# First stage of a one-core transformer kernel: normalisation by ScalarE, ternary weights made from PSUM, attention weights split in the stage

**Profiler page.** One profiled execution on the slowest core, in us unless ns is written; L12 is line 12 of the kernel. 1 busy time (PEld: TensorE's weight loads), 2 busy tenths in 40 slices (PEclk: granted clock), 3 DMA queues, 4 the chain that ended last, 5 costly groups with the idle time before them and its releaser, 6 DMA issues.

```text
span 1074.3 us, 42245 instructions
## 1 busy us (share of the span) xinstructions
PE 1014.4 (94%) x19150; PEld 917.1 (85%) x19150; DVE 652.4 (61%) x1315; ACT 469.4 (44%) x875; POOL 129.4 (12%) x114
## 2 busy tenths in 40 slices
PE   5798689998999999999999999999999999899998
PEld 4677568888989999998999899989999998788997
DVE  6999798776244554653564465446546546757783
ACT  4222476663334334443443343343344334546663
POOL 2316173212000000000000000000000000112130
PEclk8999899999999999999999999999999999999999
DMA  9200140001333422432342333324323333200101
GB/s 296 52 1 0 69 167 2 0 1 79 107 93 101 130 93 84 138 102 81 119 122 82 101 109 112 102 80 125 98 82 127 114 121 101 85 27 31 40 30 50
DMA packets 60685, 92.71 MB, mean 86 GB/s; under 512 B 7008, under 2 KB 50400, under 8 KB 59488
## 3 DMA queue, kind: packets, MB, share of 16 engines
q1 hardware_dynamic: 60512, 90.07, 26.4%
HBM read 48.63 MB, written 41.42 MB: 84 GB/s over the span
## 4 chain that ended last, share of the span: by engine, by line
PE 72%; issue 1%; DVE 1%; ACT 1%; POOL 0%; POOLq 0%
PE bank L213 7%; PE bank L214 6%; PE bank L215 6%; PE bank L1087 6%; PE bank L1113 5%; PE bank L1098 5%; PE bank L1147 4%; PE bank L1135 3%; PE bank L1124 3%; PE bank L1077 3%; PE bank L1148 3%; PE bank L1149 3%; PE bank L1163 3%; PE bank L1181 3%; PE bank L1182 3%; PE bank L1078 3%
## 5 line engine op out<-in xcount | busy, mean ns | idle before, releaser
L1505 DVE STREAM_TRANSPOSE k<-kt 128x512 f32<-128x512 f32 x64 | 43.4, 697 | 109.4 <-ACT kt L1364 58.8
L1369 ACT COPY qt<-bank 128x512 f32<-128x512 f32 x64 | 37.5, 587 | 154.1 <-PE bank L215 154.1
L1526 DVE TENSOR_TENSOR state_s<-bank,state_s 128x256 f32<-128x256 f32 x124 | 46.8, 420 | 72.3 <-ACT ut L1382 70.3
L1364 ACT COPY kt<-bank 128x512 f32<-128x512 f32 x64 | 37.5, 587 | 119.5 <-PE bank L215 119.5
L213 PE MATMUL bank<-ln_xhi,wk_hi 128*128 128x256 f32 x256 | 76.2, 298 | 3.5 <-POOL state_z L1021 3.5
L1147 PE MATMUL bank<-wo_hi,ot_hi 128*128 128x256 f32 x256 | 76.8, 300 | 1.4 <-issue 1.4
L213 PE MATMUL bank<-ln_xhi,wq_hi 128*128 128x256 f32 x256 | 75.5, 295 | 0.0
L214 PE MATMUL bank<-ln_xlo,wk_hi 128*128 128x256 f32 x256 | 73.2, 286 | 1.3 <-issue 1.3
L1148 PE MATMUL bank<-wo_lo,ot_hi 128*128 128x256 f32 x256 | 73.6, 288 | 0.0
L1149 PE MATMUL bank<-wo_hi,ot_lo 128*128 128x256 f32 x256 | 73.5, 287 | 0.0
L215 PE MATMUL bank<-ln_xhi,wk_lo 128*128 128x256 f32 x256 | 73.0, 285 | 0.1
(11 more groups left out here) (155 smaller groups left out, 3016.9 us busy)
## 6 DMA issues: line engine op xcount, KB each, us to landing
k_rows_scratch<-k SPq DMA_DIRECT2D x32, 512.0 KB, 2.7
k<-k_rows_scratch SPq DMA_DIRECT2D x128, 128.0 KB, 3.5
u_rows_scratch<-sc_and_k SPq DMA_DIRECT2D x31, 512.0 KB, 3.1
landed<-u_rows_scratch SPq DMA_DIRECT2D x124, 128.0 KB, 3.2
out_dram<-xres SPq DMA_DIRECT2D x16, 256.0 KB, 2.1
xres<-in_L_attn_a_x_dram SPq DMA_DIRECT2D x4, 512.0 KB, 7.2
w_nat<-in_L_ffn_W_dram SPq DMA_DIRECT2D x2, 1024.0 KB, 8.9
xres<-in_L_attn_a_x_dram SPq DMA_DIRECT2D x2, 1024.0 KB, 15.6
```

**Timings so far.**

| what | value |
|---|---|
| time, median of three | 1076.37 us |
| time of the profiled execution | 1076.05 us |
| its span in the trace | 1074.3 us |
| TensorE busy | 1014.4 us, 94% |
| VectorE busy | 652.4 us, 61% |
| ScalarE busy | 469.4 us, 44% |
| GpSimd busy | 129.4 us, 12% |
| mean granted TensorE clock | 0.986 of full |

**Reference program.**

```python
def _ternary(w):
    scale = jnp.maximum(jnp.mean(jnp.abs(w)), 1e-08)
    w_t = jnp.clip(jnp.round(w / scale), -1.0, 1.0)
    ...
def _L0_attn_a_ref(x, gamma, w_qkva):
    xn = _rmsnorm(x, gamma)
    qkva = jnp.einsum('bnd,ed->bne', xn, w_qkva)
    q, kv, a = (qkva[..., :d], qkva[..., d:2 * d], qkva[..., 2 * d:])
    a = jax.nn.sigmoid(a)
    ...
    return q * kv_scan
x = L0_attn_a_x
x = x + _L0_attn_a_ref(_layernorm(x), gamma, w_qkva)
x = x + _L0_ffn_ref(_layernorm(x), W1, b1, W2, b2)      # gelu(x @ tern(W1).T + b1) @ tern(W2).T + b2
x = x + _L0_attn_b_ref(_layernorm(x), W_q, W_k, W_v, W_o)
x = x + _L0_ffn_ref(_layernorm(x), W1, b1, W2, b2)
```

**Modification.** Stage A is written anew, and unrolled over its eight steps.

- x is normalised by ScalarE (Identity with a scale and a bias for each row), from a factor and a shift that GpSimd prepares; the chain rstd, std, product, maximum, reciprocal is replaced by one maximum and one power of the variance. Only block 0 is still normalised by VectorE. The normalisation of the first block for stage B goes to ScalarE as well.
- W1 and W2 are no longer compared as a whole. TensorE turns the raw weights in eight groups of 512 columns, one group in each of steps 2 to 5 and two in each of steps 6 and 7; ScalarE applies Relu and Sign to each group out of PSUM, and VectorE combines it with the other comparison.
- The Q, V, K and O weights are split into high and low parts in steps 2 to 5, in four pieces each, by ScalarE and GpSimd. Stage B no longer splits anything.
- x is loaded block by block, the order of the loads is another, and 16 transposes of the identity go ahead of the first weights.
- A projection starts with the products that need only high parts.

The diff, cut to its core (of replaced functions the new form):

```diff
...
+            wa_nat = place("wa_nat", 16, [P, QKVA // P, D])
+            w1_nat = place("w1_nat", 24, [P, FC, D])
+            w2_nat = place("w2_nat", 32, [P, DC, FF])
+            gate = place("gate", 40, [P, B, DC, BLK])
+            scan = place("scan", 48, [P, B, DC, BLK])
+            raw = [place(f"raw{n}", kb, [P, DC * H * DK]) for n, kb in enumerate((64, 56))]
+            abs_dump = place("abs_dump", 56, [P, FC * D])
+            y = place("y", 72, [P, B, DC, BLK])
+            wa_hi = place("wa_hi", 80, [P, DC, QKVA], FP32R)
+            wa_lo = place("wa_lo", 86, [P, DC, QKVA], FP32R)
+            below = [place(f"below{n}", 92 + 2 * n, [P, BLK]) for n in range(2)]
+            ones = place("ones", 96, [P, P])
+            small = place("small", 97, [P, 64])
+            abs_sum, thr, minus_thr = small[:, 0:2], small[:, 2:4], small[:, 4:6]
+            carry, table_filler, zeros = small[:, 6:10], small[:, 10:11], small[:, 12:16]
...
+            def wt_groups(t):
+                return {2: (0,), 3: (1,), 4: (2,), 5: (3,), 6: (4, 5), 7: (6, 7)}.get(t, ())
+            SPLITS = ("q", "v", "k", "o")
+            def split_of(t):
+                return t - 2 if 2 <= t < 2 + len(SPLITS) else None
+            def split_pieces(m):
+                src = raw[m % 2]
+                if SPLITS[m] in "qk":
+                    def ring(x, piece):
+                        return x[:, piece * BLK:(piece + 1) * BLK].rearrange("p (n k c) -> p n k c", n=2, k=DC)
+                    spread = src[:, :].rearrange("p (k c) -> p k c", k=DC)
+                    return [(spread[:, :, n * 2 * P:(n + 1) * 2 * P].rearrange("p k (n c) -> p n k c", c=P),
+                             ring(wk_hi, n), ring(wk_lo, n)) for n in range(4)]
+                hi, lo = (wv_hi[:, :, :].rearrange(flat), wv_lo[:, :, :].rearrange(flat)) if SPLITS[m] == "v" else (wo_hi, wo_lo)
+                cut = [slice(n * BLK, (n + 1) * BLK) for n in range(4)]
+                return [(src[:, c], hi[:, c], lo[:, c]) for c in cut]
+            def x_block(n):
+                return n % B, n // B
...
+                for half, loaded in enumerate((x_half, x_loaded[0])):
+                    sp.dma_start(rows(0, 0, half * 2, 2).rearrange("p (n d) -> p n d", d=D),
+                                 x_view[0, :, half * 2:half * 2 + 2, :]).then_inc(loaded, 16)
                 wa_view = wqkva_d.rearrange("(n p) d -> p n d", p=P)
+                for n in WA_ORDER:
                     sp.dma_start(wa_nat[:, n * DC:(n + 1) * DC, :], wa_view[:, n * DC:(n + 1) * DC, :]).then_inc(wa_loaded[n], 16)
+                load_x(1)
+                load_x(2)
                 sp.dma_start(w1_nat[:, :, :], w1_d.rearrange("(n p) d -> p n d", p=P)).then_inc(w12_loaded[0], 16)
+                load_x(3)
                 sp.dma_start(w2_nat[:, :, :], w2_d.rearrange("(n p) d -> p n d", p=P)).then_inc(w12_loaded[1], 16)
+                load_x(4)
+                load_x(5)
...
+                load_raw(0)
+                load_x(6)
+                load_x(7)
+                sp.wait_ge(abs_done, 2)
+                load_raw(1)
                 sp.dma_start(b1_sb[:, :], b1_d.rearrange("(n p) -> p n", p=P), allow_slow_non_contiguous=True).then_inc(bias_loaded, 16)
                 sp.dma_start(b2_sb[:, :], b2_d.partition_broadcast(P)).then_inc(bias_loaded, 16)
+                sp.wait_ge(split_low, 4)
+                for part, split in enumerate((wk_hi, wk_lo)):
+                    sp.dma_start(wq_dram[part], split[:, :].bitcast(FP32)).then_inc(split_saved, 16)
+                load_raw(2)
+                sp.wait_ge(split_low, 8)
+                load_raw(3)
+                sp.wait_ge(split_saved, 32)
...
+                def prepare(n):
+                    b, i = x_block(n)
+                    if i:
+                        pool.wait_ge(ln.normalised[b], START + i * CH)
+                    if i == NBLK:
+                        ln.pool_rstd(pool, b, NBLK)
+                        scale = ln_rstd
+                        pool.wait_ge(ln.rstd_done[b], START + NBLK + 1)
                     else:
+                        scale = factor
+                        pool.wait_ge(ln.moments_done[b], START + (i + 1) * CH)
+                        nc.gpsimd.tensor_scalar(guarded[:, b, :], ln_moments[:, b, :, 1], VAR_GUARD, None,
+                                                ALU.max).then_inc(guard_done[b], 1)
+                        pool.wait_ge(guard_done[b], i + 1)
+                        nc.gpsimd.tensor_tensor(factor[:, b, :], guarded[:, b, :], minus_half[:, :],
+                                                ALU.pow).then_inc(factor_done[b], 1)
+                        pool.wait_ge(factor_done[b], i + 1)
+                    nc.gpsimd.tensor_tensor(mean_factor[:, b, :], ln_moments[:, b, :, 0], scale[:, b, :],
+                                            ALU.mult).then_inc(mean_done[b], 1)
+                    pool.wait_ge(mean_done[b], i + 1)
+                    nc.gpsimd.tensor_tensor(shift[:, b, :], zeros, mean_factor[:, b, :],
+                                            ALU.subtract).then_inc(shift_done[b], 1)
+                for n in range(B):
+                    prepare(n)
+                for t in range(STEPS):
+                    prepare(t + B)
+                    m = split_of(t)
+                    if m is not None:
+                        if SPLITS[m] == "k":
+                            pool.wait_ge(split_saved, 32)
+                        for piece, (src, hi, lo) in enumerate(split_pieces(m)):
+                            pool.wait_ge(split_high, 4 * m + piece + 1)
+                            nc.gpsimd.tensor_tensor(lo, src, hi.bitcast(FP32), ALU.subtract).then_inc(split_low, 1)
...
+                def warm_up():
+                    for n in range(WARM_UPS):
+                        nc.tensor.transpose(bank[WARM][:, n % 4 * P:(n % 4 + 1) * P], ident[:, :], ident[:, :])
...
+                def transpose_ternary(t, g):
+                    b, i = x_block(t + 1)
+                    pe.wait_ge(ln.low_done[b], START + (i + 1) * DC)
+                    pe.wait_ge(w12_loaded[0 if g < WT // 2 else 1], 16)
                     if g > 1:
                         pe.wait_ge(wt_done, g - 1)
...
+                            if h == 0 and what == "kv":
+                                pe.wait_ge(ln.high_done[b], START + i * DC + k + 1)
+                            nc.tensor.matmul(bank[dst][:, :], wa_hi[:, k, cols], ln.xhi[:, b, k, :], start=(k == 0), stop=False)
+                            nc.tensor.matmul(bank[dst][:, :], wa_lo[:, k, cols], ln.xhi[:, b, k, :], start=False, stop=False)
+                        for k in range(DC):
+                            if h == 0 and what == "kv":
+                                pe.wait_ge(ln.low_done[b], START + i * DC + k + 1)
+                            last = nc.tensor.matmul(bank[dst][:, :], wa_hi[:, k, cols], ln.xlo[:, b, k, :],
+                                                    start=False, stop=(k == DC - 1))
                         last.then_inc(ready[b], 1)
...
+                def transpose_x(n):
+                    b, i = x_block(n)
+                    if n:
+                        before_b, before_i = x_block(n - 1)
+                        pe.wait_ge(ln.low_done[before_b], START + (before_i + 1) * DC)
+                    done = sum(len(wt_groups(t)) for t in range(n - 1))
+                    if done:
+                        pe.wait_ge(wt_done, done)
+                    for c in range(CH):
+                        pe.wait_ge(ln.normalised[b], START + i * CH + c + 1)
+                        for k in range(DC):
+                            last = nc.tensor.transpose(bank[XB[k]][:, c * P:(c + 1) * P],
+                                                       ln.xn[:, b, c, k * P:(k + 1) * P], ident[:, :])
+                            if c == CH - 1:
+                                last.then_inc(ln.transposed[b], 1)
+                def step(t):
+                    project(t, 0)
+                    if t:
+                        transpose_x(t + 1)
+                        transpose_y(t - 1)
+                        project(t, 1)
                     else:
+                        project(t, 1, ("kv", "a"))
+                        transpose_x(t + 1)
+                        project(t, 1, ("q",))
+                    if t == 1:
                         pe.wait_ge(abs_done, 2)
+                        pe.wait_ge(x_added[0], START + 2)
+                        nc.tensor.matmul(bank[SUMB][:, 0:2], ones[:, :], abs_sum, start=True, stop=True)\
                             .then_inc(sum_done, 1)
+                    for g in wt_groups(t):
+                        transpose_ternary(t, g)
...
+                def normalise(n):
+                    b, i = x_block(n)
+                    if i:
+                        act.wait_ge(ln.transposed[b], START + i * DC)
+                    act.wait_ge(shift_done[b], i + 1)
```

(121 more changed lines are left out.)

308 lines of the change are left out of this document (78 added, 230 removed).

**Outcome.** New time over old: 0.9734, so faster.

| what | before | after |
|---|---|---|
| time, median of five | 1076.73 us | 1050.75 us (1044.30 to 1052.24) |
| ratio, 95% interval | | 0.9734 [0.9704, 0.9763] |
| time of the profiled execution, its span | 1076.05, 1074.3 us | 1044.3, 1042.3 us |
| mean granted TensorE clock | 0.986 | 0.994 |

The forecast gain was 20.4 us. The profiled execution of the kernel after is the fastest of its five, so the traces show a larger difference, 32.0 us between the spans, than the medians do.

A forecast was written before the change was run, and what follows sets the result against it. The prediction took TensorE to bound the middle of stage A, with the gain at its ends. From 1076.4 us it took 18 us for stage A and 2 us for stage B, giving 1056 us, between 1050 and 1064.

The forecast's parts named there:

- the hole between VectorE and GpSimd that it named: Stage A, 100 to 120 us: whole-matrix operations block each other, TensorE waits 7.01 us, clock falls to 0.71; the change removes it.
- TensorE bounds the middle, so taking work off VectorE there gives nearly nothing.: Middle of stage A: TensorE issues without pause, about 10 us a step; relieving VectorE, busy 9.39 of 10 us, gains nearly nothing.
- A step costs about 10 us of TensorE, the work of the stage is 83.5 us, and its two holes close.: Stage A: 8 x 10 us plus 3.5 us for ternary transposes is 83.5 us; 29.6 us of 113.1 are waits and slow clock.
- The 5 us left in for stalls: Stage A: some 5 us kept for the threshold in step 2 and for ScalarE's fuller queue.
- The end of the stage stays.: End of stage A: last scan, turn, add, low parts and barrier keep their 6.5 us.
- The forecast of 18 us less for this stretch: First projection to first matmul of stage B: 83.5 + 6.5 + 5 = 95 us instead of 113.1.
- The first projection starts at about 14 us as before.: Start of stage A: the first projection, at 14.59 us before, begins no earlier, so no gain there.
- In the second stage half of 3.9 us comes back.: Stage B: TensorE loses 3.9 us of 28 us during Q and K splitting; half returns, 2 us.
- The strongest way to the other side: Stage A: ScalarE's queue and GpSimd's chain set 12.5 us steps, losing 20 us, time 1077 us; overall same 0.03, slower 0.03.

The follow-up runs named there:

- the kernel with whole splits: Kernel after, with VectorE normalising every block again and each of four weight matrices split in one piece per engine instead of four: 1056.53 us, ratio 0.9819.
- the one with four pieces: Kernel after, with the normalisation of every block given back to VectorE and weights still split in four pieces: 1050.79 us, ratio 0.9768.

**Why the prediction fell short.**

The forecast was 1056 us in a range from 1050 to 1064; the kernel took 1050.75 us by its median and 1047.7 us by the ratio to the kernel before. The direction was right, and the hole between VectorE and GpSimd that it named was there; the gain of 20.4 us was too small against 28.6 us. What the sum lacked are two terms that it put at nothing: the earlier start of the first projection, 4.0 us in the traces, and the two stages whose code is unchanged, 8.2 us in the traces. The first stage itself came out as forecast, in part by luck.

**The main cause of the measured gain, its largest single part, is that in the first stage no long GpSimd operation stops VectorE any more.** In the kernel before, a comparison and two subtractions of 2048 columns on GpSimd held up VectorE operations from SBUF to SBUF: a maximum over four elements took 5.34 us instead of 0.17, a normalisation 5.55 us instead of 1.38. A second comparison held up nothing, and delayed the two subtractions. With the comparisons done on one column and the subtractions left out (ScalarE wrote a copy in their place), the kernel before fell from 1077.5 to 1064.2 us (ratio 0.9886, 12.3 us), and the first matmul of the second stage came 14.5 us earlier, of the 22.2 us that the change moved it.

- *"TensorE bounds the middle, so taking work off VectorE there gives nearly nothing."* This step missed, by the traces. With the normalisation given back to VectorE in the new kernel the first stage was 5.4 us longer (first matmul of the second stage at 110.9 us instead of 105.5), and the ratio to the kernel before was 0.9768 instead of 0.9734, 3.7 us, which the two intervals do not set apart from nothing. VectorE had been busy 9.39 of 10 us before the change, and an engine so full can delay TensorE even when TensorE is nearly full as well: behind the first step TensorE waited 2.05 us for it at once.
- *"A step costs about 10 us of TensorE, the work of the stage is 83.5 us, and its two holes close."* From the first projection to the second stage the prediction had 95 us, and 94.8 us were measured. The hole that it named, at 100 to 120 us, was there, and a second of the same kind, at 32 to 38 us, was in its sum as part of the waits, but was not seen for what it was. From gate to gate (the first sigmoid of a step on ScalarE) the steps took 9.9 to 11.4 us after the change. The 5 us left in for stalls were about right.
- *"The end of the stage stays."* It became longer: from the last gate to the second stage 10.9 us instead of 9.0. The last two groups of ternary weights now pass through ScalarE (Relu, Sign) and VectorE behind the last gate; VectorE ends them at 100.28 us, and TensorE turns the block for the second stage at 100.38. The forecast of 18 us less for this stretch was hit all the same, beside 18.3 us measured: 14.7 us in the two steps with the holes, 2.2 us ahead of the first gate, where TensorE no longer runs at half clock, and 3.3 us in the other steps, which the prediction had at nearly nothing, less 1.9 us at the end. That the last two cancel in part is luck.
- *"The first projection starts at about 14 us as before."* This term was missed by 4.0 us: the projection started at 10.63 us instead of 14.59. With the old order of loads in the new kernel (the first block of x in one load, the second block ahead of the weights) it started at 12.79 us, so 2.2 us are the order of the loads, though that kernel's ratio to the one before, 0.9734, is no other than the new kernel's. Where the rest lies was not tried: the shorter chain to the factor, the projection that begins before all low parts are there, and the transposes of the identity ahead of the weights are open. The clock was 0.50 from 15 to 20 us before and 1.00 after.
- *"In the second stage half of 3.9 us comes back."* Right: TensorE lost 1.1 instead of 3.9 us in the like stretch, and the stage as a whole took 1.6 us less (136.4 instead of 138.0 us). A standstill as in the first stage lies in that stretch before the change: beside four subtractions of 512 columns in a row, 6.02 us, four normalising operations took 4.30 us instead of 1.38, and TensorE waited 1.2 us for them.
- *What was not in the sum:* the two stages whose code is unchanged took 8.2 us less in the profiled executions. Moving the tiles by 32 bytes, both ways, did not do it (ratios 0.9723 in the new kernel and 1.0020 in the old). Writing out the loop of the first stage in the old kernel, with no other change, made that kernel 7.8 us faster (ratio 0.9928), with the first stage as long as before in the trace. So the unrolling is the likely cause of most of the 8.2 us, but its trace shows only 2.2 us behind the first stage, and the new kernel with the old order of loads, unrolled too, took 942.9 us from the second stage on instead of 936.8. The prediction knew that the stage was unrolled and gave it no price. What in the instruction streams does it stays open.

The pieces add up to what was measured: 12.3 us (GpSimd's long operations), 3.7 us (normalisation), 7.8 us (unrolling) and 4.0 us (early start) are 27.8 us, beside 28.6 us. Each of the first three has an uncertainty of about 3 us, they were measured in different kernels, and the last is read from traces alone, so the agreement shows no more than that nothing large is missing. The strongest way to the other side, in which the chain over ScalarE and GpSimd would set a step of 12.5 us and the time would be 1077 us, did not come: the longest step took 11.4 us, with ScalarE busy 5.7 to 7.3 of 10 us.

**What to carry to other kernels.**

Look in the trace for a tiny VectorE operation with a long duration, and for the GpSimd operation whose end is its end: a median hides it (0.17 us), the maximum shows it (5.34 us). Where the two engines must work side by side, keep apart the operations that held each other up here: GpSimd's on whole matrices, and on VectorE the normalisation, the maximum and those with two inputs in SBUF. The normalisation went to ScalarE here. VectorE's operations that read PSUM and its statistics kept their usual times beside GpSimd (a scan 1.28 us, four statistics 1.39 us). Short pieces on GpSimd are no cure by themselves, as four in a row still stretched the normalisation from 1.38 to 4.30 us. An engine that is busy 94% of the time beside a full TensorE isn't free: price its relief by what waits for it in single steps, and give a rewrite of the code ahead of untouched stages some us of its own in the range.

**What the runs showed that was not expected.**

- GpSimd is held up as well: its subtraction of 2048 columns took 6.54 us instead of 4.60 when it started 2.2 us before the end of a VectorE operation with two inputs in SBUF. The two engines can also take turns: beside four subtractions of 512 columns in a row, three normalising operations took 1.38 us each instead of 0.40.
- Reading and writing SBUF is not enough to be held up: VectorE's statistics (0.42 us each) and a copy of one element (0.15 us) lay wholly inside a GpSimd operation and took their usual times.
- Unrolling a loop in one stage made the kernel faster without making that stage shorter: ratio 0.9928 [0.9902, 0.9953], with the end of the stage at 128.0 us instead of 127.7. How much of it lies in the stages behind, one trace of each kernel does not settle (944.4 us instead of 946.6).
- A shift of all tiles by 32 bytes changes the recorded time of a 256-column fp32r matmul from 280 to 283 ns (medians, in both kernels, in step with the address) and leaves the kernel's time as it is.
- The clock fell behind a wait of TensorE in one kernel and not in another with the same wait: behind 2.05 us of idling in step 0 the granted clock from 20 to 25 us was 0.66 in the kernel with whole splits, and 1.00 in the one with four pieces, though up to there both issue the same instructions.
